# Context in four transfers, x turned ahead of the last value tile, later loads paced, first output pieces split after the first scores

## What was changed

- The context (4 chunks of 189 KB) comes in four transfers instead of one and three joined, each with a semaphore of its own; the first eight pieces are issued behind other arrivals than before, and x and cols before more of the pieces. TensorE's filler products between the chunks of K(0) are 3, 2 and 1 steps instead of 2 once.
- N (turn of x) stands ahead of the value tile V(0,2) instead of behind it.
- K1.0, O0.0 and K1.1 are split after R(0) instead of before S(0). The order of the pieces themselves, and of the blocks, stays.
- Loads 3 to 11 each wait until the load two before has landed; the first three broadcast rows are issued after loads 5, 8 and 9 instead of after load 3.
- ACT issues the transfer of a later head's query weights after, and not before, it writes q_high.

```diff
--- before.py
+++ after.py
@@ -78,7 +78,7 @@
 
 
 def _work():
-    o = [("K", 0), ("K", 1), ("LN", 0)] + [("V", 0, t) for t in range(KT)] + [("N", 0), ("Q", 0), ("Q", 1)]
+    o = [("K", 0), ("K", 1), ("LN", 0), ("V", 0, 0), ("V", 0, 1), ("N", 0), ("V", 0, 2), ("Q", 0), ("Q", 1)]
     for n in range(NHEAD):
         quad, j = divmod(n, QH)
         h = n % H0
@@ -123,7 +123,7 @@
 
     o = [("X",) + u for u in (pieces[0], pieces[1], ("V0", 0), ("V0", 1))]
     after = {("K", 0): [("V0", 2), ("V0", 3)], ("V", 0, 2): pieces[2:QH],
-             ("Q", 0): [("V1", 0), ("V1", 1)], ("Q", 1): [("V1", 2), ("V1", 3)] + pieces[QH:LEAD + 2]}
+             ("Q", 0): [("V1", 0), ("V1", 1)], ("Q", 1): [("V1", 2), ("V1", 3)], ("R", 0): pieces[QH:LEAD + 2]}
     at = 0
     for w in work:
         if w[0] in name:
@@ -180,6 +180,7 @@
 
 LOADS = [[0], *([1 + i + j for j in range(PIECES)] for i in range(0, SINGLE, PIECES))]
 LOADS += [[i] for i in range(1 + SINGLE, len(STREAM))]
+PACED = range(1 + SINGLE // PIECES, 12)
 AT, PART_OF = {}, {}
 for _i, _load in enumerate(LOADS):
     for _j, _b in enumerate(_load):
@@ -325,7 +326,7 @@
 
         raw_loaded = [sem(f"raw_loaded{i}") for i in range(RAW)]
         part_loaded = {(i, j): sem(f"part_loaded{i}_{j}") for i, load in enumerate(LOADS) for j in range(len(load) - 1)}
-        ctx_loaded = sem("ctx_loaded")
+        ctx_loaded = [sem(f"ctx_loaded{k}") for k in range(C - 1)]
         q_loaded = [sem(f"q_loaded{i}") for i in range(QRING)]
         vrow_loaded = sem("vrow_loaded")
         row_loaded = [sem(f"row_loaded{i}") for i in range(ROWSLOTS)]
@@ -383,8 +384,8 @@
                 eng.wait_ge(raw_loaded[i % RAW], 16 * (i // RAW + 1))
 
         def context_loaded(eng, k):
-            if k == 0:
-                eng.wait_ge(ctx_loaded, 16)
+            if k < C - 1:
+                eng.wait_ge(ctx_loaded[k], 16)
             else:
                 loaded(eng, "ctxT")
         plain = lambda name, k, lo, n: slot(name)[:, k * D + lo:k * D + lo + n]
@@ -477,11 +478,11 @@
                     sp.dma_start(rowbuf[i % ROWSLOTS][:, :], d["rows"][i:i + 1, :].broadcast_to((SQ, D))
                                  ).then_inc(row_loaded[i % ROWSLOTS], 16)
 
-                def load_context(k, n):
-
-                    part = slice(k * SKP, (k + n) * SKP)
+                def load_context(k):
+
+                    part = slice(k * SKP, (k + 1) * SKP)
                     sp.dma_start(slot("ctxT")[:, part], d["ctxT"][:, part]).then_inc(
-                        raw_loaded[0] if k + n == C else ctx_loaded, 16)
+                        ctx_loaded[k] if k < C - 1 else raw_loaded[0], 16)
 
                 def load_piece(n):
 
@@ -492,34 +493,46 @@
                 def load_query(n):
                     sp.dma_start(qraw[:, n, :], d["qw"][n]).then_inc(q_loaded[n], 16)
 
-
-                load_context(0, 1)
+                def piece_loaded(n):
+                    loaded(sp, PIECE_ORDER[n])
+
+
+                load_context(0)
                 load_piece(0)
-                load_context(1, C - 1)
-                sp.wait_ge(ctx_loaded, 16)
+                load_context(1)
+                load_context(2)
+                context_loaded(sp, 0)
+                load_context(3)
+                piece_loaded(0)
                 load_piece(1)
-                loaded(sp, ORDER[0][1:])
-                load_piece(2)
                 sp.dma_start(cols[:, :], d["cols"]).then_inc(cols_loaded, 16)
                 context_loaded(sp, 1)
+                load_piece(2)
+                context_loaded(sp, 2)
                 load_piece(3)
-                loaded(sp, ORDER[1][1:])
+                context_loaded(sp, 3)
                 load_piece(4)
-                loaded(sp, ORDER[2][1:])
+                piece_loaded(1)
                 load_piece(5)
-                loaded(sp, ORDER[3][1:])
+                piece_loaded(2)
                 sp.dma_start(x[:, :], d["x"]).then_inc(x_loaded, 16)
+                piece_loaded(3)
                 load_query(0)
+                piece_loaded(4)
                 load_query(1)
+                piece_loaded(5)
                 load_piece(6)
                 load_piece(7)
                 sp.dma_start(vrow[:, :], d["vrows"][0:1, :]).then_inc(vrow_loaded, 16)
                 load_query(2)
 
-                after = {AT[("V1", PIECES - 1)]: lambda: [load_row(r) for r in range(ROWSLOTS)],
+                after = {PACED[0] + 2: lambda: load_row(0), PACED[0] + 5: lambda: load_row(1), PACED[0] + 6: lambda: load_row(2),
                          AT["l1o"]: lambda: [load_row(3), load_row(4)], AT["m1up3"]: lambda: load_row(5),
                          AT["l2o"]: lambda: [load_row(6), load_row(7)]}
-                for i in range(1 + SINGLE // PIECES, len(LOADS)):
+                for i in range(PACED[0], len(LOADS)):
+
+                    if i in PACED:
+                        sp.wait_ge(raw_loaded[(i - 2) % RAW], 16 * ((i - 2) // RAW + 1))
                     load(i)
 
                     if i in after:
@@ -588,8 +601,8 @@
                     bank_turn(pe, ("K", n))
                     for k in range(C):
                         if n == 0:
-                            if k == 1:
-                                busy(2, xbank)
+                            if k:
+                                busy(4 - k, xbank)
                             pe.wait_ge(ctx_split, k + 1)
                         mm = products(pe, unit_bank(("K", n))[:, 0:SKB], part(f"K{quad}", j, k * P, P),
                                       c.at(slice(None), k, slice(0, SKB)), k == 0, k == C - 1)
@@ -978,13 +991,12 @@
 
                 def Q(n):
                     unit_done(act, ("Q", n))
-                    if n + QRING < NHEAD:
-
-                        act.dma_start(qraw[:, n % QRING, :], d["qw"][n + QRING]).then_inc(q_loaded[n % QRING], 16)
                     if n >= 2:
                         act.wait_ge(s_done, n - 1)
                     nc.scalar.activation(q.high[:, n % 2, :], unit_bank(("Q", n))[:, 0:SQ], ACT.Identity,
                                          bias=qcols[:, n:n + 1]).then_inc(proj_high, 1)
+                    if n + QRING < NHEAD:
+                        act.dma_start(qraw[:, n % QRING, :], d["qw"][n + QRING]).then_inc(q_loaded[n % QRING], 16)
                     if n == 1:
                         act.wait_ge(brow_done, C + 1)
                         nc.scalar.copy(brow[:, 0:D], xbank[0:KW, :]).then_inc(brow_out, 1)
```

## The program it belongs to

```python
h = _layer_norm(x, ln1_scale, ln1_offset)
qh = (h @ wq + bq).reshape(b, q_len, H, K)          # H 16, K 128
kh = (kv_in @ wk + bk).reshape(b, t, H, K)          # t 375, one bias key more is joined on
vh = (kv_in @ wv + bv).reshape(b, t, H, K)
weights = softmax(einsum('bqhk,bthk->bhqt', qh, kh) / scale, axis=-1)
x = x + einsum('bhqt,bthk->bqhk', weights, vh).reshape(b, q_len, H * K) @ wo + bo
```

## Baseline

| what | value |
|---|---|
| time, median of 3 runs (lowest to highest) | 428.63 us (428.23 to 429.04) |
| profiled execution, its time | 430.02 us |
| its span, slowest core; all cores | 428.1 us; 422.7 to 428.1 us |
| TensorE matmul busy | 408.0 us (95%) |
| VectorE, ScalarE, GpSimd busy | 256.0, 229.6, 83.2 us |
| HBM read | 66.50 MB |
| granted clock of the cores | 0.992 to 1.000 |

### Its profile

How to read it: one execution, slowest core, us unless ns; L and a number is a source line. 1 busy time by engine, 2 the same in 40 slices (tenths; PEclk the granted TensorE clock), 3 DMA queues, 4 the chain that set the end, 5 groups by cost and what they waited for, 6 DMA issues and landing times.

```text
span 428.1 us, 8061 instructions; the slowest of 8 cores (422.7 to 428.1 us)
## 1 busy us (share of the span) xinstructions
PE 408.0 (95%) x2915; PEld 357.7 (84%) x2915; DVE 256.0 (60%) x566; ACT 229.6 (54%) x564; POOL 83.2 (19%) x142
## 2 busy tenths in 40 slices
PE   6987999999999999999999999999999999899897
PEld 6866998999997889988999989997767987666796
DVE  2656666666677655665765754583693572787521
ACT  4535365464576365545544753473495562798310
POOL 1702232322234031432322321001001201000000
PEclk9998999999999999999999999999999999999999
DMA  6999954343463254443334423479622389800000
GB/s 180 222 323 334 318 191 153 122 155 127 142 225 117 100 172 135 136 149 122 101 123 136 184 100 109 158 257 314 223 100 41 137 275 271 305 2 2 2 0 23
DMA packets 15255, 67.26 MB, mean 157 GB/s; under 512 B 1720, under 2 KB 2424, under 8 KB 8944
## 3 DMA queue, kind: packets, MB, share of 16 engines
q1 hardware_dynamic: 10770, 58.77, 41.3%
q10 hardware_dynamic: 4446, 7.97, 6.3%
HBM read 66.50 MB, written 0.23 MB: 156 GB/s over the span
## 4 chain that ended last, share of the span: by engine, by line
PE 82%; DMA 6%; ACT 4%; DVE 3%; issue 2%; SPq 1%; POOL 1%; ACTq 0%; DVEq 0%
PE bank_proj L251 11%; PE bank_proj L250 11%; PE bank_proj L252 11%; PE bank_proj L616 6%; PE bank_o L648 5%; DMA raw<-in_block 4%; PE bank_x L250 4%; PE bank_x L252 3%; PE bank_x L251 3%; PE bank_o L678 3%; PE bank_s L678 3%; PE bank_t L633 2%; PE bank_o L789 2%; ACT ps L1089 2%; PE bank_s L769 2%; PE bank_t L769 2%
## 5 line engine op out<-in xcount | busy, mean ns | idle before, releaser
L1192 DVE TENSOR_TENSOR piece_low<-raw,piece_high 128x512 fp32r<-128x512 f32 x100 | 71.4, 737 | 9.0 <-ACT piece_high L927 9.0
L1585 POOL TENSOR_SCALAR p<-p,rinv 112x376 f32<-112x376 f32 x32 | 39.3, 1228 | 167.8 <-DVE rinv L1292 167.8
L927 ACT CAST piece_high<-raw 128x512 fp32r<-128x512 f32 x100 | 59.4, 619 | 5.3 <-DMA raw<-in_block 5.0
L250 PE MATMUL bank_proj<-ctxT_high,piece_high 128*128 128x376 f32 (+1 forms) x144 | 48.7, 338 | 2.2 <-DVE ctxT_low L1298 1.7
L251 PE MATMUL bank_proj<-ctxT_low,piece_high 128*128 128x376 f32 (+1 forms) x144 | 48.4, 336 | 0.0
L252 PE MATMUL bank_proj<-ctxT_high,piece_low 128*128 128x376 f32 (+1 forms) x144 | 48.4, 336 | 0.0
L250 PE MATMUL bank_proj<-vblock_high,ctxT_high 128*126 128x512 f32 (+1 forms) x120 | 46.9, 390 | 0.4 <-DVE vblock_low L1192 0.4
L251 PE MATMUL bank_proj<-vblock_low,ctxT_high 128*126 128x512 f32 (+1 forms) x120 | 46.5, 387 | 0.0
L252 PE MATMUL bank_proj<-vblock_high,ctxT_low 128*126 128x512 f32 (+1 forms) x120 | 46.4, 387 | 0.0
L965 ACT ACTIVATE kT_high<-bank_proj,cols 128x375 fp32r<-128x375 f32 x32 | 18.3, 573 | 39.4 <-PE bank_proj L252 39.4
L1192 DVE TENSOR_TENSOR vblock_low<-raw,vblock_high 128x512 fp32r<-128x512 f32 x38 | 31.4, 833 | 11.7 <-ACT vblock_high L927 11.7
(11 more groups left out here) (236 smaller groups left out, 863.3 us busy)
## 6 DMA issues: line engine op xcount, KB each, us to landing
raw<-in_block SPq DMA_DIRECT2D x32, 1024.0 KB, 5.7
qraw<-in_qw ACTq DMA_DIRECT2D x29, 256.0 KB, 3.0
raw<-in_m0up SPq DMA_DIRECT2D x4, 1024.0 KB, 5.1
raw<-in_m1up SPq DMA_DIRECT2D x4, 1024.0 KB, 8.0
raw<-in_block SPq DMA_DIRECT2D x8, 256.0 KB, 4.4
row<-in_rows SPq DMA_DIRECT2D x8, 224.0 KB, 11.3
raw<-in_l1q SPq DMA_DIRECT2D x1, 1024.0 KB, 10.1
raw<-in_l1kl SPq DMA_DIRECT2D x1, 1024.0 KB, 6.6
```

What stands on the lines that cost most here:

```text
L250: pe.matmul(out, sh, mh, start=first, stop=False)
L927: nc.scalar.copy(split_piece(u)[0], raw_piece(u)).then_inc(w_high, 1)
L1192: nc.vector.tensor_tensor(low, raw_piece(u), high, ALU.subtract).then_inc(w_split, 1)
L1585: nc.gpsimd.tensor_scalar(p[:, n % 2, 0:SKB], p[:, n % 2, 0:SKB], rinv[:, n % 2:n % 2 + 1], None, ALU.mult).then_inc(p_normed, 1)
```

## Measured

New time over old: 0.990, so faster.

| | before | after |
|---|---|---|
| time, median | 428.79 us (428.23 to 429.04) | 424.62 us |
| ratio of the times, 95% interval | | 0.990 (0.988 to 0.992) |
| profiled execution, its time | 430.02 us | 424.90 us |
| its span, slowest core | 428.1 us (core 0) | 423.0 us (core 2) |
| its median core | 425.5 us | 421.7 us |

The kernel is 4.2 us faster, 1.0%. The forecast was a gain of 6.95 us by the sum, and 422.0 us as the time. One execution of after lies far above the others (477.85 us, one die at a clock of 0.82) and is left out of the ratio, and without it the median of after is 424.3 us.

What follows compares the result with a forecast made beforehand. TensorE, 95% busy, was taken to bound the kernel, its early idle time passing to the end one for one. Terms 3.0 + 1.8 + 1.15 + 1.0 = 6.95 us gave 421.7 us, stated as 422.0 us, between 419.6 and 425.0.

Steps and rivals of the forecast that it cites:

- the sum: Whole kernel: 3.0 + 1.8 + 1.15 + 1.0 = 6.95 us saved, giving 421.7 us, stated as 422.0 us for a small new wait.
- Pacing and later rows: Load queue: they give V1 and its follower more of the queue, keeping V1 in time; worth nothing by itself.
- The wait of 3.0 us ahead of the first transpose: Softmax weights: splits behind R(0) let scores meet their softmax some 4 us sooner; 3.0 us go whatever the block does.
- The lower clock behind that wait: Nine value products at about 0.43 us instead of 0.23 us; with TensorE kept busy, 1.8 us saved too.
- The turn of x ahead of the last value tile: Ahead of V(0,2): puts 2.8 us of value products over the featT copies, taking the 1.15 us ahead of Q(0).
- The front: Start, K(0): single context chunks land one by one from about 6 us; gross up to 2 us, counted 1.0 us.

## Looking back

### Why the prediction missed the size of the gain

The forecast, 422.0 us within 419.6 to 425.0 us, held the measured 424.62 us, and its direction was right. The sum of 6.95 us was too large by 2.8 us, and one of its steps named the wrong cause. That the time still fell into the range is in part luck, for two errors pull against each other: 4.8 us were credited to moving the splits of K1.0, O0.0 and K1.1, which are worth about 1 us, and nothing to the later rows, which are worth about 3 us.

The main cause of the measured 1.0% is that two things come together. The new front (the first transfers and the filler products) and the turn of x bring the first scores 2.0 us earlier in the median (27.3 to 25.3 us), and the three broadcast rows, moved behind the weight blocks, let the blocks be there by then. With the rows alone put back right behind the block V1 the kernel took 0.9969 of the time of before, with everything in place 0.990: 0.69% or about 3 us of the 4.2 us hang on where 672 KB of rows stand in the queue. The two ratios are from different measurements. Side by side on one chip, the kernel with only the rows put back took 0.9969 and the one with only the pacing taken out 0.9904 (0.9876 to 0.9932), a difference of 2.8 us. Neither half does it alone: later rows and pacing put into the kernel before gave 1.5 us, everything but the later rows 1.3 us, and all together 4.2 us.

- Pacing and later rows, taken together as worth nothing by themselves. This is the step that failed. The rows are worth about 3 us inside the change, and pacing and rows together 1.5 us in the kernel before (0.9964). The pacing, by contrast, was rightly set at nothing as far as these runs can tell: without it the ratio was 0.9904. By an estimate from the 340 GB/s that the queue moved, the rows' 672 KB take 2.0 us; with the rows early ScalarE started on the block behind K1.0 1.7 to 4.5 us later than without the pacing, over the eight cores (33.4 to 36.5 us on core 5).
- The wait of 3.0 us ahead of the first transpose, said to go whatever the block does once the splits stand behind the first softmax. Wrong as a cause of the gain. With the splits moved but the rows early and the pacing out, ScalarE waited for the block of K1.0 again on all eight cores, for 0.9 to 2.6 us, this time ahead of the copy of a value tile that TensorE needs, and the ratio was 0.9971. The moved splits alone, put into the kernel before, gave 0.9973 or 1.2 us, where this step and the next were to give 4.8 us. An engine that works in a fixed order and stands at a late transfer holds up whatever stands next; with the blocks in time the moved splits are worth about 1 us (0.9925 without them, an interval that overlaps with that of the full change), of which 0.3 us are seen in the median between first scores and first output product (21.97 to 21.71 us).
- The lower clock behind that wait, 1.8 us. The mechanism held, at a slightly smaller size: the nine value products on the slowest core of before took 1.5 us more than at the full clock, as their starts from 38.27 to 41.91 us show. Between 36 and 46 us two of eight cores of before had it (granted clock 0.83) and none of after, and on a core on which early rows had brought back a wait of 2.3 us the granted clock was 0.57 in a stretch of 4 us behind it, with value products 0.42 us apart instead of 0.23 us. These are TensorE's two levels, 1.2 and 2.4 GHz, the lower one granted for a part of the stretch. The length of the wait alone does not tell which core gets it: in before the waits of 3.00 and 1.81 us had it behind them and the one of 2.16 us did not. The Trainium skill, "TensorE: Matmul & The Clock Gate", section "HAM oscillation", describes how matmuls behind a wait for a transfer run at the lower rate; the trace agrees on the cores named.
- The turn of x ahead of the last value tile, 1.15 us. Right as to the wait, and somewhat small as to what hangs on it. With it alone put back the wait of 1.15 us was on every core, another 0.5 us came back between first scores and first output product (22.22 against 21.71 us in the median), and the ratio was 0.9929 (0.9902 to 0.9957).
- The front, 1.0 us, from context chunks that land one by one. Near as a size of the time (with the front alone put back the ratio was 0.9926, about 1.1 us, within overlapping intervals), but a large part of its mechanism was not seen: with the old front TensorE ran 8 to 18 of the 21 key products behind the first chunk at its lower rate, on 3 of 8 cores of before and on 22 of 24 cores in three later profiles with the same front; with the new front none did so for more than 5. The core that the forecast was read from, core 0 of before, was one of those at the full rate, so its rows could not show it; core 1 of before, at a granted clock of 0.50 from 9.0 to 14.5 us, did.
- The sum itself. It added the waits of one core, the slowest of one execution. That core had the 3.0 us wait and the lower clock; five of eight had a wait of 0.5 us there and the full clock behind it. The last core after the change is another one, late by its front transfers (first value product at 13.8 us where the median is 12.7 us), so from the last core of before to the last of after the stretch up to the first scores gained 0.1 us and not 2.15 us, and the stretch from there to the first output product 4.7 us, against 4.8 us forecast. And the profiled execution of before, at 430.02 us, was itself 1.2 us above the median of its kind, so that even the 5.1 us between the two profiles shrink to 4.2 us between the medians.

The Trainium skill, "DMA: Bandwidth & Descriptors", section "Queues, rings and completion order", states that on each of the engines that a transfer is spread over descriptors are consumed in ring order. By that, 672 KB ahead in the same queue hold up each block behind them, and a bound on how many loads are in flight changes nothing about their order. The trace agrees: with early rows the block behind K1.0 came 3.0 us later on core 5, and without the pacing, with seven loads issued far ahead, the block of K1.0 was there in time on all cores.

A further 0.3 us came behind the first output product (374.7 to 374.4 us). A wait of 0.3 us for q_low in the second half of the first layer is gone from the waits of after. By elimination the cause is that the query transfers are issued behind the write of q_high: the stretch is 374.4 us in the median in each of the seven kernels that have this part (374.3 to 374.6 us over their cores), though each other part is missing from at least one of them, and it is 374.7 us in the three that lack it (374.6 to 374.8 us). This part was not undone by itself.

### What to carry to other kernels

Where a stage is fed by one saturated queue, list what stands in the queue ahead of the first thing that an engine stops for, and move whatever is needed later behind it: here three small rows, first used at 64 us in before, cost about 3 us, more than any of the compute orders. Undo the parts of a combined change one at a time and read each on all cores: the slowest core of one execution shows the worst of eight, and a wait removed there uncovers the next core and not the full amount. An earlier start is only kept if the transfers behind it are as early. And look at the first microseconds of every core, at the granted clock and at the distance between equal matmuls: here the slowest core of before ran at the full rate where three others did not, and on 5 of the 25 cores that ran at the lower rate there, in four profiles with the old front, only the distance told.

### What was not expected of the hardware

- Eight cores with the same program start their first value product up to 3.8 us apart (12.1 to 15.8 us in before), by when their transfers land and by the rate at which TensorE starts. Between 36 and 46 us, with the queue full, the cores of before moved 330 to 348 GB/s each. The Trainium skill, "HBM Reference", section "Specifications (TRN2)", gives about 358 GB/s for each of two cores that share a stack, and the trace is close to it.
- With the old front TensorE's rate at the start differs from core to core: from the second context chunk on it was the full rate on 7 of 32 cores, and on the others it came up only at 12 to 16 us. So the first value product was at 13.2 us in the median in the profile of before, and at 15.0 to 15.1 us in three later profiles with the same front; with the new front it was at 12.7 us, and at 12.9 to 13.4 us (medians) in the five later ones. The granted clock shows this on 20 of these other 25 cores (0.50 to 0.53 over the slow products); on the other five it reads 1.00 although the products ran 0.31 us apart, on one of them up to 14 us. The distance between the starts of equal products shows it on all.
- The row transfers of 224 KB took 11.3 us in the median from issue to landing (core 0 of before), and without the pacing seven blocks of 1 MB issued far ahead took 21.5 us in the median (core 3). That is time in the queue; the block of K1.0 was not late for it on any core.
